# First loads, statistics and base rows of a node pass made in the last steps of the edge pass; first residual products in two PSUM places

**Profile.** One profiled execution on the slowest core, in us unless ns is written; L12 is line 12 of the kernel. 1 busy time (PEld: TensorE's weight loads), 2 busy tenths in 40 slices (PEclk: granted clock), 3 DMA queues, 4 the chain that ended last, 5 costly groups with the idle time before them and its releaser, 6 DMA issues. The chain is left out here.

```text
span 2853.8 us, 68726 instructions
## 1 busy us (share of the span) xinstructions
PE 2680.4 (94%) x21454; PEld 2399.8 (84%) x21454; DVE 2576.8 (90%) x5421; ACT 2215.8 (78%) x4353; POOL 2099.8 (74%) x2029
## 2 busy tenths in 40 slices
PE   2799999999999998499999999999999999999998
PEld 2677777777777775499999999999999999999996
DVE  5599999999999997499999999999999999999994
ACT  2566666666666663499999999999999999999982
POOL 6666666666666640588888888888888888888881
PEclk9999999999999999599999999999999999999998
DMA  7477777777777753789999999999999989988973
GB/s 268 133 233 239 236 230 235 232 234 238 233 236 228 239 174 116 268 313 351 337 331 336 329 321 324 324 319 318 322 313 316 320 313 312 320 308 310 319 257 120
DMA packets 256710, 777.93 MB, mean 273 GB/s; under 512 B 79719, under 2 KB 87699, under 8 KB 256371
## 3 DMA queue, kind: packets, MB, share of 16 engines
q1 hardware_dynamic: 183980, 563.28, 55.4%
q0 software_dynamic: 69312, 210.37, 25.3%
q10 hardware_dynamic: 3176, 1.29, 0.2%
HBM read 638.90 MB, written 236.69 MB: 307 GB/s over the span
## 5 line engine op out<-in xcount | busy, mean ns | idle before, releaser
L909 PE MATMUL ps<-wr_bd,arena 128*128 128x128 f32 x4704 | 599.0, 278 | 25.3 <-DVE arena L1253 22.0
L909 PEld LDWEIGHTS ps<-wr_bd,arena 128*128 128x128 f32 x4704 | 567.7, 194 | 28.8 <-issue 25.7
L626 POOL DMA_INDIRECT arena<-agg_scratch,nrow x392 | 440.2, 1123 | 79.9 <-issue 67.5
L604 POOL TENSOR_SCALAR arena<-csr_neg,mv,r_n 128x768 f32<-128x768 f32 x392 | 387.3, 988 | 50.7 <-PE ps L763 37.1
L1248 DVE SCALAR_TENSOR_TENSOR ps<-ps,r_n,arena 128x768 f32<-128x768 f32 x392 | 399.0, 1018 | 27.0 <-PE ps L909 18.0
L659 ACT ACTIVATE arena<-ps 128x512 f32<-128x512 f32 x588 | 315.4, 594 | 115.2 <-PE ps L780 84.7
L1253 DVE SCALAR_TENSOR_TENSOR arena<-ps,arena 128x768 f32<-128x768 f32 x392 | 375.3, 958 | 13.4
L616 POOL TENSOR_SCALAR arena<-arena,nm_n,r_n 128x768 f32<-128x768 f32 x392 | 383.8, 979 | 0.8 <-POOL r_n L595 0.6
L708 ACT ACTIVATE t_hi<-ps 128x768 fp32r<-128x768 f32 x392 | 314.6, 803 | 88.9 <-PE ps L763 88.9
L696 ACT ACTIVATE arena<-arena,mv 128x768 f32<-128x768 f32 x392 | 367.8, 938 | 12.8
L1260 DVE TENSOR_TENSOR t_lo<-ps,t_hi 128x768 fp32r<-128x768 f32 x392 | 373.6, 953 | 3.0 <-ACT t_hi L708 3.0
(11 more groups left out here) (204 smaller groups left out, 6225.0 us busy)
## 6 DMA issues: line engine op xcount, KB each, us to landing
arena<-in_x SPq DMA_DIRECT2D x196, 768.0 KB
arena<-in_x_cols SPq DMA_DIRECT2D x392, 384.0 KB
out<-arena SPq DMA_DIRECT2D x195, 768.0 KB, 5.7
agg_scratch<-agg_ring SPq DMA_DIRECT2D x196, 384.0 KB
dst_all<-in_dst_rows SPq DMA_DIRECT2D x28, 256.0 KB
arena<-in_x,e_slot POOLq DMA_INDIRECT x392
arena<-agg_scratch,nrow POOLq DMA_INDIRECT x392
dst_all<-in_dst_rows SPq DMA_DIRECT2D x28, 192.0 KB
```

What stands on the lines that cost most here:

```text
L604: pool.tensor_scalar(g_ring[:, g, :].rearrange("p (c f) -> p c f", f=P), csr_neg[:, None, :].to_broadcast([P, NC, P]), mv1[:, w, 2 * (v % ...
L626: pool.indirect_dma_start(g_ring[:, g, :], None, agg_d, bass.IndirectOffsetOnAxis(nrow[:, v, 3:4], 0), bounds_check=EP - 1, oob_is_err=Fal ...
L909: last = nc.tensor.matmul(pair(1)[:, i * P:(i + 1) * P], xt_ring[:, g, i * P:(i + 1) * P], wr_bd[:], start=True, stop=True)
```

**Timings so far.**

| What | Value |
| --- | --- |
| measured time, median of 3 | 2829.86 us (2828.59 to 2830.64) |
| profiled execution's span | 2853.8 us |
| TensorE busy, share of the span | 2680.4 us, 94% |
| VectorE, ScalarE, GpSimd busy | 2576.8, 2215.8, 2099.8 us |
| mean granted TensorE clock | 0.979 |
| 1110 to 1120 us: TensorE, VectorE, ScalarE busy of 10 us | 5.83, 8.67, 0.31 |
| 1140.0 to 1169.3 us: TensorE, VectorE busy of 29.3 us; DMA share | 12.75, 19.21; 0.92 |
| 1169.3 to 1180.0 us: TensorE, VectorE busy of 10.7 us; DMA share | 2.93, 1.42; 0.56 |
| 1260 to 1300 us: TensorE, VectorE, ScalarE busy of 40 us | 40.00, 38.45, 37.83 |

**Computes.**

```python
def gnn(h, src, dst):                       # h = layernorm(x)
    ft = einsum('nhd,od->nho', h.reshape(n, 12, 64), W)
    a1, a2 = sum(ft * attn_l, -1), sum(ft * attn_r, -1)
    e = leaky_relu(a1[src] + a2[dst], 0.2)
    w = exp(e - segment_max(e, dst)[dst])
    alpha = w / maximum(segment_sum(w, dst)[dst], 1e-16)
    agg = segment_sum(alpha[:, :, None] * ft[src], dst)
    res = einsum('nhd,od->nho', h.reshape(n, 12, 64), W_res)
    return relu((agg + res).reshape(n, 768))
x = x + gnn(layernorm(x), src, dst)
t = layernorm(x)
x = x + concat(expert_rows(t[:6]), gelu(t[6:] @ W1 + b1) @ W2 + b2)
```

**Patch.**

- The loads of x and row indices of the first ten units (EX) are issued by SyncE one pair per chunk from the store of chunk EC-12 on, those of the first seven transposed units (EG) from chunk EC-7 on. The remaining node loads wait for s_keep.
- ScalarE takes mean and squares of six units after the last softmax factors (s_alpha) and ahead of the exponential of the edge fix, of four more after it, and then issues the load of the last rows (o_last).
- VectorE makes the variances of four pairs in steps EC+18 to EC+21; GpSimd makes their powers and seven base rows, four of them before the gather of the first rows and three behind it.
- The residual products of units 0 to 7 alternate between pair(1) and pair(2) in PSUM; the first down product, which writes pair(2), waits for y of unit 7. TensorE no longer waits for s_frow.
- Three small tiles of the edge fix are put elsewhere in SBUF.

```diff
+EX = 10
+EB = 8
+EG = GR
...
-        sel_sb = part(17108, D, rows=HEADS)
-        tb = part(17876, EC, 4, rows=HEADS)
-        coef_t = part(19052, 2, 3, HEADS, rows=EH)
+        sel_sb = part(7680, D, rows=HEADS)
+        tb = part(8448, EC, 4, rows=HEADS)
+        coef_t = part(35036, 2, 3, HEADS, rows=EH)
...
+
+        def res_ps(b, t):
+
+            return pair(2) if isinstance(b, int) and t < EB and t % 2 == 1 else pair(1)
...
+            def load_x(v, q):
+                j = v // PAIR
+                sp.dma_start(x_ring[:, v:v + PAIR, :], x_v[ds(q, 1)].rearrange("q p k c -> p (q k) c")).then_inc(d_x[j], 16)
+
+            def load_rows(v, q):
+                j = v // PAIR
+                sp.dma_start(nrow[:, v:v + PAIR, :].rearrange("p k c -> p (k c)"), row_v[ds(q, 1)].rearrange("q p k -> p (q k)"))\
+                    .then_inc(d_x[j], 16)
+
+            def load_xt(g, t):
+                sp.dma_start(xt_ring[:, g, :], x_cols[ds(t, 1)].rearrange("t f c -> f (t c)")).then_inc(d_xt[g], 16)
...
-
-            sp.wait_ge(d_scat_first, 16 * BODY)
-            sp.wait_ge(d_scat[0], 16 * (EC // 2 - G))
-            sp.wait_ge(d_scat[1], 16 * (EC // 2 - G))
-
+                        sp.wait_ge(d_scat_first, 16 * BODY)
+                        sp.wait_ge(d_scat[0], 16 * (EC // 2 - G))
+                        sp.wait_ge(d_scat[1], 16 * (EC // 2 - G))
+                    if isinstance(b, int) and EC - 12 <= co_ < EC - 12 + EX // PAIR:
+                        load_x(PAIR * (co_ - EC + 12), co_ - EC + 12)
+                        load_rows(PAIR * (co_ - EC + 12), co_ - EC + 12)
+                    if isinstance(b, int) and EC - 7 <= co_ < EC - 7 + EG:
+                        load_xt(co_ - EC + 7, co_ - EC + 7)
+
+            sp.wait_ge(s_keep, 1)
             for b in turns(sp, NT // U, 1):
                 for u in range(U):
                     t = b * U + u
-                    if u % PAIR == 0 and exists(t, NT):
+                    if u % PAIR == 0 and exists(t, NT) and not (isinstance(t, int) and t < EX):
                         v = u % XR
-                        j = v // PAIR
...
+                        load_x(v, q)
...
+                        load_rows(v, q)
                     tx = t - L_XT
-                    if exists(tx, NT):
+                    if exists(tx, NT) and not (isinstance(tx, int) and tx < EG):
...
+                        load_xt(g, tx)
...
+            def power(w, q):
+                pool.wait_ge(s_ven, q)
+                settle(pool)
+                pool.tensor_tensor(r_n[:, w, :], ve_n[:, w, :], half[:, 0:4], ALU.pow).then_inc(s_rn, 1)
+
+            def base_row(v, g, t):
+                w = (v // PAIR + 1) % (XR // PAIR)
+                at_least(pool, s_z1, t - GR + 1)
+                settle(pool)
+                pool.tensor_scalar(g_ring[:, g, :].rearrange("p (c f) -> p c f", f=P),
+                                   csr_neg[:, None, :].to_broadcast([P, NC, P]),
+                                   mv1[:, w, 2 * (v % PAIR):2 * (v % PAIR) + 1], r_n[:, w, v % PAIR:v % PAIR + 1],
+                                   ALU.mult, ALU.mult).then_inc(s_base, 1)
+
+            for q in range(1, 3):
+                power(q, q)
+            pool.wait_ge(s_rn, 2)
+            for t in range(4):
+                base_row(t, t, t)
...
             for u in range(AR):
                 pool.wait_ge(d_agg[u], 16 * (EC // AR))
             pool.wait_ge(s_idx, 1)
             for n in range(2):
                 pool.indirect_dma_start(o_first[:, n, :], None, agg_d,
                                         bass.IndirectOffsetOnAxis(idx_i[:, n:n + 1], 0)).then_inc(d_first, 16)
+            for q in range(3, 5):
+                power(q, q)
+            pool.wait_ge(s_rn, 4)
+            for t in range(4, EG):
+                base_row(t, t, t)
             pool.wait_ge(d_first, 32)
             pool.wait_ge(s_olast, 1)
             pool.tensor_tensor(o_first.rearrange("p n (h d) -> p n h d", h=HEADS),
...
-                    if u % PAIR == 1 and exists(q - 1, NQ + 4):
-                        w = u // PAIR % (XR // PAIR)
-                        pool.wait_ge(s_ven, q)
-                        settle(pool)
-                        pool.tensor_tensor(r_n[:, w, :], ve_n[:, w, :], half[:, 0:4], ALU.pow).then_inc(s_rn, 1)
+                    if u % PAIR == 1 and exists(q - 1, NQ + 4) and not (isinstance(q, int) and q < 5):
+                        power(u // PAIR % (XR // PAIR), q)
                     tb_ = t - L_BASE
-                    if exists(tb_, NT):
...
+                        base_row((u - L_BASE) % XR, (u - L_BASE) % GR, tb_)
...
+            def mean_of(v, j, t):
+                k = v % PAIR
+                w = (v // PAIR + 1) % (XR // PAIR)
+                act.wait_ge(d_x[v // PAIR], 32 * (j + 1))
+                at_least(act, s_st1, 2 * t)
+                at_least(act, s_base, t - XR + 1)
+                nc.scalar.activation(junk[:, 0, :], x_ring[:, v, :], ACT.Copy, scale=1.0 / D,
+                                     accum_out=mv1[:, w, 2 * k:2 * k + 1]).then_inc(s_st1, 1)
+
+            def squares_of(v, t):
+                k = v % PAIR
+                w = (v // PAIR + 1) % (XR // PAIR)
+                act.wait_ge(s_st1, 2 * t + 1)
+                nc.scalar.activation(junk[:, 0, :], x_ring[:, v, :], ACT.Square, bias=mv1[:, w, 2 * k:2 * k + 1],
+                                     scale=-1.0, accum_out=q_st[:, w, k:k + 1]).then_inc(s_st1, 1)
+
+            act.wait_ge(s_alpha, NG)
+            for t in range(6):
+                mean_of(t, 0, t)
+                squares_of(t, t)
             act.wait_ge(s_gap, 1)
             nc.scalar.activation(gap, gap, ACT.Exp).then_inc(s_gexp, 1)
+            for t in range(6, EX):
+                mean_of(t, 0, t)
+                squares_of(t, t)
             for u in range(AR):
                 act.wait_ge(d_agg[u], 16 * (EC // AR))
             act.dma_start(o_last, tail_v[:, :, P - 1, :]).then_inc(d_last, 16)
@@ -689,12 +744,8 @@
...
-                                             scale=-1.0, accum_out=q_st[:, w, k:k + 1]).then_inc(s_st1, 1)
+                    if exists(ts, NT) and not (isinstance(ts, int) and ts < EX):
+                        squares_of((u - 1) % XR, ts)
...
+                    if exists(t, NT) and not (isinstance(t, int) and t < EX):
+                        mean_of(u % XR, U // XR * b + u // XR, t)
...
-            pe.wait_ge(s_frow, 2)
...
+                        if isinstance(td, int) and td == 0:
+                            pe.wait_ge(s_y, EB)
...
-                        at_least(pe, s_y, tr)
+                        at_least(pe, s_y, tr - 1 if isinstance(tr, int) and tr <= EB else tr)
                         for i in range(NC):
-                            last = nc.tensor.matmul(pair(1)[:, i * P:(i + 1) * P], xt_ring[:, g, i * P:(i + 1) * P],
+                            last = nc.tensor.matmul(res_ps(b, tr)[:, i * P:(i + 1) * P], xt_ring[:, g, i * P:(i + 1) * P],
...
+            def variances(w):
+                V.tensor_scalar(ve_n[:, w, 0:2], q_st[:, w, 0:2], 1.0 / D, EPS, ALU.mult, ALU.add)
+                V.tensor_scalar(nm_n[:, w, :], s_st[:, w, :], -1.0 / D, None, ALU.mult)
+                V.tensor_scalar(ve_n[:, w, 2:4], q_st[:, w, 2:4], 1.0 / D ** 3, EPS, ALU.mult, ALU.add)\
+                    .then_inc(s_ven, 1)
...
+                    if isinstance(b, int) and EC + 18 <= c <= EC + 21:
+                        dve.wait_ge(s_st1, 4 * (c - EC - 17))
+                        variances(c - EC - 17)
...
+                        z = res_ps(b, ty)
+                        V.scalar_tensor_tensor(z, z, r_n[:, w, k:k + 1], g_ring[:, g, :],
                                                ALU.mult, ALU.add).then_inc(s_z1, 1)
...
-                        V.scalar_tensor_tensor(y_ring[:, v, :], pair(1), 0.0, x_ring[:, v, :], ALU.max, ALU.add,
+                        V.scalar_tensor_tensor(y_ring[:, v, :], z, 0.0, x_ring[:, v, :], ALU.max, ALU.add,
...
+                    if u % PAIR == 0 and exists(q - 1, NQ + 4) and not (isinstance(q, int) and q < 5):
...
+                        variances(w)
```

More of the change, by code:

```diff
@@ L473, in _ @@
                     t = b * U + u
-                    if u % PAIR == 0 and exists(t, NT):
+                    if u % PAIR == 0 and exists(t, NT) and not (isinstance(t, int) and t < EX):
                         v = u % XR
-                        j = v // PAIR
-                        n = U // XR * b + u // XR
                         q = b * (U // PAIR) + u // PAIR
@@ L480, in _ @@
                         settle(sp)
-                        sp.dma_start(x_ring[:, v:v + PAIR, :], x_v[ds(q, 1)].rearrange("q p k c -> p (q k) c"))\
-                            .then_inc(d_x[j], 16)
+                        load_x(v, q)
                         at_least(sp, d_g[(u - XR) % GR], 16 * (U // GR * b + (u - XR) // GR + 1))
@@ L486, in _ @@
                         settle(sp)
```

(26 more changed lines are left out.)

**Effect.** The kernel needs nearly the same time, 0.21% less.

The changed kernel took 2823.76 us, median of 20 runs, against 2830.0 us of the kernel before (the 20 runs of before hold three disturbed ones, of 6.8 to 11.3 ms, which the comparison leaves out). The ratio is 0.9979, 95% interval 0.9973 to 0.9986: faster by 0.21%; the medians lie 6.2 us apart. The forecast was 2815 us, a gain of 15 us. The profiled execution spans 2824.6 us; that of before spans 2853.8 us and reaches the last chunks about 24 us later, in a stretch that the change does not touch. So the two are compared by distances from one instruction that both have, the last copy of the softmax table (COPY tab<-m_row, at 1118.55 before and 1094.91 after).

A forecast was written before the change was run, and what follows sets the result against it. A chain of waits was taken to bound the edge fix, then residual products the ramp, with TensorE busy all through afterwards. Gains of 3 + 10.7 + 1.5, about 15 us, gave 2815 us, range 2806 to 2824.

The forecast's parts named there:

- The end of the edge fix comes forward by 4.3 us: Last edge chunks: without crowding of the last rows' load, the transposes come about 4.3 us earlier, limited by the keep-product copy.
- The early statistics, variances and loads cost 1.5 us ahead of it: Edge fix: four variance sets on VectorE and ScalarE's statistics around the exponential take 1.5 us off, leaving net 3.
- loads that crowd the small table reads: Before the last chunks: 6.5 MB of loads delay ScalarE's statistics, then VectorE; some 20 us slip, 2836 us; slower 0.03.
- The slower work behind it: Edge fix: no term of its own; extra variances and statistics were covered by the 1.5 us taken off.
- Two PSUM places and base rows made beforehand bring the first second norm from 28.1 to 17.4 us after the first gather: Node ramp: products alone set the pace, about 2.9 us a unit instead of 5.1; a gain near 10.7 us.
- The next units give about 1.5 us: Two or three units after the first second norm, 5.1 us each before: about 1.5 us more as TensorE idles less.
- from there the gain stays: Rest of the node units: TensorE is busy all through with the same work, so the gain is kept.

**Why the prediction was right in its direction and too large in its size.**

The main cause of the measured outcome: of some 17 us that the change gains, about 12 are taken back ahead of the gain. The forecast was a gain of 15 us, the measured one is 6.2. The gain is 3.8 us in the edge fix, 11.3 from the first gather to the first second norm and 2.2 in the units behind it. The loss is a new wait of 9.4 us of VectorE for the edge fix's table, crowded out by the early loads, and 2.1 us of slower work behind it. With the early x loads cut to a sixth of their bytes, all instructions kept, that wait fell from 9.42 us to none and the time from 2823.76 to 2814.83 us, 15.6 us below the kernel before: without this wait the change gives about what was forecast. With the early loads alone in the kernel before, the wait was 9.17 us and the time 2833.51 us against 2830.45.

- **The end of the edge fix comes forward by 4.3 us, because the load of the last rows is no longer crowded: right.** VectorE's 6.47 us wait for these rows is gone (with the early loads alone it was 0.58 us), and the chain then hangs on the copy of the keep products, ahead of the scans by 2.80 us of wait. From the factors to the first gather it is 19.5 us instead of 23.3, which is 3.8 less.
- **The early statistics, variances and loads cost 1.5 us ahead of it: this is the step that failed.** They cost 11.6 us (44.84 less 33.24, from the last table copy to the factors done). The prediction put the loads in the account of what they leave, the last rows, and not of what they meet. They are 6.7 MB in all (the prediction said 6.5). Ten units of x, 3.9 MB of them, were issued from 5 us before to 7 us after the table's small write. The DMA engines went from 0.57 to 1.00 busy, the write's way to the first read's issue from 1.54 to 5.64 us, and the seven reads' issues from 5.68 to 11.40 us. ScalarE issues them in order, and VectorE had 13.5 us of other work to hide all that behind, not 23. The prediction did name loads that crowd the small table reads, as a way to the slower side at 20 us and with a small chance, by way of ScalarE's statistics; its sum held nothing for it. What the runs show is a wait of VectorE for the table itself, 9.4 us.
- **The slower work behind it, taken as part of the same 1.5 us: 2.1 us.** Four sets of variances add 0.8 us up to the factors; the factors then last 9.02 instead of 7.75 us, as GpSimd writes base rows at that moment; with the x loads moved behind the table reads the base rows were done earlier, and the factors lasted 7.80 us.
- **Two PSUM places and base rows made beforehand bring the first second norm from 28.1 to 17.4 us after the first gather: right in the mechanism, with some luck in the number.** It came at 16.8 us (81.17 less 64.38). The prediction took 2.9 us a unit, the product at the lower clock. Four units at 2.9 instead of 5.1 us give 8.8 us and not the 10.7 forecast; for the other 1.9 the sum has no term. What was measured for four units is 9.8 us instead of 20.4, 2.4 a unit, because the first two products were done ahead and TensorE's clock rose near the end of the fourth unit's product. The places carry it: with all residual products in one place, and everything else of the change kept, the time was 2835.63 us, 11.9 above the changed kernel and even 5 above the one before. Statistics and base rows made early gave nothing without them: from z (VectorE's first residual step) of unit 0 to z of unit 8 it was 38.2 us, as before, and the time was 2.1 us above that of the early loads alone (2833.51). Two places without the early rows were not tried, so what they would bring alone stays open.
- **The next units give about 1.5 us, and from there the gain stays: right.** They gave 2.2 us, and z of unit 8 to the end lasts 1636.4 us, 1636.3 before.

Part of the ramp's gain is TensorE's clock. With two places the granted clock is 0.50, the 1.2 GHz level, while TensorE is busy almost without a gap from 1166 to 1171 us, and 1.00, the 2.4 GHz level, from 1171.5 us on, 12 us after the first gather. It is 0.51 once more from 1178 to 1181 us, after 4 us in which TensorE was busy for 1.58 us. With all residual products in one PSUM place the first product at the upper level comes 37.0 us after the first gather, as in the kernel before. How much of the gain is the clock's was not measured apart. The Trainium skill, TensorE: Matmul & The Clock Gate, Part 1: The HAM clock gate, says that the throttled clock is the default and that activity releases it; the traces of the changed kernel and of the one with one place agree: twelve matmuls take 2.90 us in the first units and 1.58 us later, and the change comes sooner where TensorE waits less between products.

That large loads slow a small transfer of another queue is what the table's timeline shows. The Trainium skill, DMA: Bandwidth & Descriptors, section Queues, rings and completion order, says that each DMA engine takes turns between the queues that have work for it, a packet at a time. The trace agrees in kind: the table's transfers went on beside the loads, but from the write's issue to the first read's issue it took 5.64 us instead of 1.54.

Moving the x loads behind the table reads, with all else kept, took the table's wait away but brought 6.6 us of waits for ScalarE's statistics, and 2820.34 us, 3.4 below the changed kernel: the 9.4 us could not be had by this order alone, since statistics and variances have their own need of early x.

**What to carry to other kernels.**

Before moving a large load to an earlier place, look at who uses the DMA engines there and what waits for it: a few kilobytes that a chain of waits hangs on can cost more than the megabytes save. Here the table's distance from issue to need, 13.5 us, was the number to set against a stretch of full DMA load. When two engines hand one buffer to and fro, a second place lets the shorter turn run beside the longer. Here it was worth 2.7 us a unit over the first four (9.8 instead of 20.4 us), more than VectorE's turn of 2.0 us, as TensorE's clock also rose earlier. Work prepared early gained no time here while that hand-over stood: 2835.63 us with it and 2833.51 without, both with the early loads.

**What the runs showed of the hardware that was not expected.**

- ScalarE's issues slowed down with the DMA engines full. Seven reads of 5.2 KB each took ScalarE's queue 759 to 902 ns an issue before, and 760 to 3559 ns, 11.40 us in all, with the x loads in flight; with a sixth of the x bytes it was 759 to 897 ns again. The DMA engines were 0.57, 1.00 and 0.82 busy in these three. Not every issue slowed: SyncE's five issues of x in the changed kernel took 0.43 to 0.45 us each. The engine that issues can lose time too, here ScalarE, which began its statistics only after the last issue.
- Some small VectorE work of the edge fix stretched while GpSimd wrote base rows. Timeline of the changed kernel:

```profile
1128.69 4.31 POOL L599 TENSOR_SCALAR arena<-csr_neg,mv,r_n 128x768 f32<-128x768 f32 x4 [0.20 <-POOL r_n L593]
...
1131.12 1.02 DVE L1242 TENSOR_TENSOR arena<-arena 12x196 f32<-12x196 f32 x1
...
1132.17 1.03 DVE L1243 TENSOR_TENSOR arena<-arena,link 12x196 f32<-12x196 f32 x1
...
1133.24 0.50 DVE L1244 TENSOR_TENSOR arena<-arena 12x196 f32<-12x196 f32 x1
```

The products of L1242 and L1243 took 1.02 and 1.03 us beside the base rows. In the kernel before, the same two took 0.49 and 0.35 us with GpSimd idle. With the loads alone, and no base rows at that time, the factors lasted 7.75 us, as before. With the x loads moved behind the table reads, the first four base rows were done 3.6 us before the factors began; the same two products took 0.49 and 0.35 us and the factors 7.80 us. So it is the base rows at the same moment, and not the rest of the change, that goes with the stretch.
